# Update stage of a GNN kernel: bias scaling on ACT, node sum on POOL, DVE's update issued before the neighbour's norm

**Profiler page.** One profiled execution on the slowest core, in us unless ns is written; L12 is line 12 of the kernel. 1 busy time (PEld: TensorE's weight loads), 2 busy tenths in 40 slices (PEclk: granted clock), 3 DMA queues, 4 the chain that ended last, 5 costly groups with the idle time before them and its releaser, 6 DMA issues.

```text
span 869.3 us, 14794 instructions
## 1 busy us (share of the span) xinstructions
PE 720.7 (83%) x5068; PEld 453.8 (52%) x5068; DVE 494.1 (57%) x1433; ACT 190.1 (22%) x355; POOL 234.9 (27%) x275
## 2 busy tenths in 40 slices
PE   2288999999978996886399992899999999698864
PEld 1155555555546783455355551788555555454421
DVE  6198997999889214986433334960232021611978
ACT  6012322111112100322011100431243121442103
POOL 3010010000004667421245532360000000210897
PEclk9599999999999999896599997899999999899788
DMA  8899998999997000324347765440600000400003
GB/s 216 292 347 373 370 363 324 381 391 408 363 350 196 10 1 1 95 71 132 125 147 240 245 212 151 122 195 30 262 0 1 0 1 0 197 1 1 0 1 118
DMA packets 31136, 146.29 MB, mean 168 GB/s; under 512 B 4130, under 2 KB 4380, under 8 KB 19795
## 3 DMA queue, kind: packets, MB, share of 16 engines
q1 hardware_dynamic: 27219, 132.71, 43.3%
q0 software_dynamic: 3840, 12.59, 3.8%
HBM read 131.05 MB, written 14.23 MB: 167 GB/s over the span
## 4 chain that ended last, share of the span: by engine, by line
PE 58%; DVE 15%; DMA 13%; POOL 6%; issue 4%; ACT 2%; POOLq 1%; SPq 0%; DVEq 0%; ACTq 0%
PE psum L1381 16%; PE psum L1432 7%; DMA X<-in_edge_attr 7%; PE psum L1515 6%; DMA spare<-in_edge_attr 5%; PE psum L1643 5%; PE psum L1654 4%; DVE late L1329 4%; PE psum L1421 4%; PE psum L1704 4%; PE psum L1437 2%; DVE ln_st L941 2%; POOL W L672 2%; DVE X L1273 1%; PE psum L1595 1%
## 5 line engine op out<-in xcount | busy, mean ns | idle before, releaser
L644 POOL TENSOR_TENSOR ln_rs<-ln_ve,small 125x1 f32<-125x1 f32 x60 | 45.0, 749 | 186.4 <-DVE ln_ve L943 184.6
L1432 PE MATMUL psum<-X 128*32 128x128 f32 x1728 | 61.8, 286 | 35.8 <-DMA X<-in_edge_attr 23.7
L1008 DVE TENSOR_SCALAR spare<-U,X 128x200 bf16<-128x200 f32 x328 | 83.5, 317 | 0.0
L1432 PEld LDWEIGHTS psum<-X 128*32 128x32 f32 x1728 | 46.9, 114 | 56.4 <-DMA X<-in_edge_attr 34.4
L1515 PE MATMUL psum<-AT,hi 125*128 125x500 f32 (+1 forms) x240 | 56.1, 369 | 21.3 <-ACT hi L784 17.8
L1381 PE MATMUL psum<-HT,W 128*128 128x417 f32 (+1 forms) x192 | 67.3, 512 | 0.0
L776 ACT ACTIVATE X<-psum 128x128 f32<-128x128 f32 x81 | 22.4, 277 | 193.2 <-PE psum L1432 193.2
L1381 PE MATMUL psum<-HT,late 128*128 128x417 f32 (+1 forms) x144 | 57.4, 555 | 3.2 <-DVE late L1329 2.2
L1515 PEld LDWEIGHTS psum<-AT,hi 125*128 125x128 f32 x240 | 41.4, 198 | 30.3 <-ACT hi L784 20.3
L1003 DVE TENSOR_TENSOR spare<-U 128x500 bf16<-128x500 f32 x82 | 55.6, 678 | 0.9 <-issue 0.9
L1515 PE MATMUL psum<-AT,lo 125*128 125x500 f32 (+1 forms) x240 | 54.6, 364 | 0.2 <-DVE lo L1066 0.2
(11 more groups left out here) (256 smaller groups left out, 1307.8 us busy)
## 6 DMA issues: line engine op xcount, KB each, us to landing
X<-in_edge_attr SPq DMA_DIRECT2D x54, 1024.0 KB, 6.3
spare<-in_edge_attr SPq DMA_DIRECT2D x27, 1024.0 KB, 6.5
picked_rows<-H SPq DMA_DIRECT2D x10, 448.0 KB
W<-in_moe_w SPq DMA_DIRECT2D x8, 512.0 KB, 7.3
W<-in_w SPq DMA_DIRECT2D x2, 2048.0 KB, 10.6
late<-in_tv_w SPq DMA_DIRECT2D x1, 4096.0 KB, 14.8
W<-in_tv_w SPq DMA_DIRECT2D x1, 4096.0 KB, 12.8
U<-expert_rows SPq DMA_DIRECT2D x9, 448.0 KB
```

Source lines behind the costliest of these rows:

```text
L644: pl.tensor_tensor(o, v, minus_half[0:v.shape[0], :], ALU.pow).then_inc(inv_std_ready, 1)
L1008: nc.vector.tensor_scalar(key_hot[s][:, j, :], iota_key, keys[s][:, j:j + 1], None, ALU.is_equal)
L1432: mm = nc.tensor.matmul(psum[s][HOT * f:HOT * (f + 1), 0:P], dst_hot[s][:, j, :], edge_rows[s][:, j * D + f * P:j * D + (f + 1) * P], star ...
```

**Old kernel.**

| | before |
|---|---|
| time, median of 3 runs | 878.88 us (875.17 to 883.96) |
| profiled execution, its own time | 871.05 us |
| its span in the trace | 869.3 us |
| mean granted TensorE clock | 0.919 |
| PE busy | 720.7 us (83%) |
| DVE busy | 494.1 us (57%) |
| ACT busy | 190.1 us (22%) |
| POOL busy | 234.9 us (27%) |

**Computes.**

```python
edge_index = jnp.stack([src, dst])
...
agg = jax.ops.segment_sum(msg, tail, num_segments=num_nodes)      # msg = (node[head] + relation) @ Wm.T + bm
agg = agg / jnp.maximum(deg, 1.0)[:, None]
update_in = jnp.concatenate((node_tokens, agg), axis=-1)
update = update_in @ Wu.T + bu
out = node_tokens + jax.nn.gelu(update, approximate=False)
mean, var = jnp.mean(out, axis=-1, keepdims=True), jnp.var(out, axis=-1, keepdims=True)
return (out - mean) / jnp.sqrt(var + 1e-05) * gamma + beta
...
x = x + _L0_gnn_ref(_layernorm(x, axis=-1), edge_attr_512, edge_index, 1250, ...)
x = x + _L0_ffn_ref(_layernorm(x, axis=-1)[None], ...)            # router logits, top 2 of 8 experts
```

**Change tried.** Four things change. ACT instead of POOL multiplies `joint_b` by `has_edge`, ahead of its Gelu loop; POOL keeps the addition. DVE waits for the tables (`consts`, 11) at the first use in `hots_of` and no longer before the loop. POOL instead of DVE adds the node to the Gelu's output, under a semaphore `root_added` that DVE waits for. DVE issues the update of tile t (L1179) ahead of the statistics and the centring of tile t-1, where it stood behind them.

```diff
@@ POOL
             pl.wait_ge(side_copied, KT + 1 + TILES)
-            pl.wait_ge(degrees_known, 1)
-            for t in range(TILES + 1):
-                if t < TILES:
-                    if t >= 2:
-                        pl.wait_ge(own_ready, t - 1)
-                    pl.tensor_scalar(bias_part[t % 2], joint_b, has_edge[:, t:t + 1], None, ALU.mult).then_inc(bias_parts, 1)
-                if t >= 1:
-                    pl.wait_ge(bias_parts, t)
-                    pl.tensor_tensor(own[t - 1], own[t - 1], bias_part[(t - 1) % 2], ALU.add).then_inc(own_ready, 1)
+            for t in range(TILES):
+                pl.wait_ge(bias_parts, t + 1)
+                pl.tensor_tensor(own[t], own[t], bias_part[t % 2], ALU.add).then_inc(own_ready, 1)
...
+            def add_node(t):
+
+                pl.wait_ge(gelu_done, t + 1)
+                pl.tensor_tensor(act_out[t % 2], act_out[t % 2], H[:, t, :], ALU.add).then_inc(root_added, 1)
+
+            add_node(0)
             for t in range(TILES):
                 inv_std("update", t)
+                if t + 1 < TILES:
+                    add_node(t + 1)
                 scale_and_shift("x1", t)
@@ ACT
+            ac.wait_ge(degrees_known, 1)
+            for t in range(TILES):
+                if t >= 2:
+                    ac.wait_ge(own_ready, t - 1)
+                nc.scalar.activation(bias_part[t % 2], joint_b, ACT.Copy, scale=has_edge[:, t:t + 1]).then_inc(bias_parts, 1)
             for t in range(TILES + LAG):
                 if t < TILES:
                     emptied(ac, ("update", t))
@@ DVE
             def hots_of(g, ts):
 
                 n = len(ts)
+                if g == 0:
+                    ve.wait_ge(consts, 11)
...
             ve.wait_ge(rows_in, 16)
-            ve.wait_ge(consts, 11)
             for t in range(TILES + LAG):
                 g = act_out[(t - 1) % 2]
-                if 1 <= t <= TILES:
-                    ve.wait_ge(gelu_done, t)
-                    chain(nc.vector.tensor_tensor(g, g, H[:, t - 1, :], ALU.add))
-                    layer_norm_stats(g, t - 1)
-                    did(nc.vector.scalar_tensor_tensor(out=g, in0=g, scalar=ln_mv[:, t - 1, 0:1], in1=rows[0:TP, 1, :],
-                                                       op0=ALU.subtract, op1=ALU.mult))
                 if t < TILES:
                     job = ("update", t)
                     full(ve, job)
                     ve.wait_ge(own_ready, t + 1)
                     frees(nc.vector.scalar_tensor_tensor(out=upd[t % 2], in0=bank(job)[0:TP, :], scalar=deg_inv[:, t:t + 1],
                                                          in1=own[t], op0=ALU.mult, op1=ALU.add), job)
+                if 1 <= t <= TILES:
+                    ve.wait_ge(root_added, t)
+                    layer_norm_stats(g, t - 1)
+                    did(nc.vector.scalar_tensor_tensor(out=g, in0=g, scalar=ln_mv[:, t - 1, 0:1], in1=rows[0:TP, 1, :],
+                                                       op0=ALU.subtract, op1=ALU.mult))
```

More of the change, by code:

```diff
@@ L354, in gnn_ffn_kernel @@
         gelu_done, beta_added = sem("gelu_done"), sem("beta_added")
+        root_added = sem("root_added")
         degrees_known, bias_parts, own_ready = sem("degrees_known"), sem("bias_parts"), sem("own_ready")
```

**Effect.** The kernel now needs 0.95% more time.

The changed kernel is slower: 887.75 us, median of 20 runs (880.88 to 895.25), against 879.83 us for the kernel before (20 runs, 874.33 to 883.96). The ratio is 1.0095, with a 95% interval of 1.0074 to 1.0117: a loss of about 1%. Its profiled execution took 890.42 us, with a span of 888.7 us.

A forecast was written before the change was run, and what follows sets the result against it. It took the update stage (about 341 to 406 us) as decisive, its steady tiles paced by PE's products behind the norm's transposes. Terms: -6.8 + 5 + 1.4 - 0.7, about -1 us, so 878 us, within 871 to 885.

The forecast's parts named there:

- The start: Head of the update stage: with bias scaling on ACT, the stage should start about 6.8 us sooner.
- What the order gives back: Steady tiles: DVE needs PE's product earlier, some 0.7 us more per tile, 5 us over about seven tiles.
- one product at the lower clock: PE's products in the update stage: one takes 4.95 us instead of 3.60, giving back 1.4 us more.
- The round of two tiles: Steady update stage: two tiles take about 6.43 + 4.6 = 11.0 us instead of 9.7.
- DVE's tile: Steady update stage: node sum leaves DVE, POOL's power is no longer covered; 4.65 us per tile instead of 4.84.
- The last tile: End of the update stage: the node sum gone from DVE saves 0.7 us.
- the rival: POOL's sum runs long, delaying second powers, and PE's clock stays low: further 1 us per tile, 888 us; no separate chance.

**Why the prediction was wrong.**

The prediction was 878 us, within 871 to 885, with a chance of 0.82 for a change within 1%. The kernel took 887.75 us against 879.83, ratio 1.0095. The change did stay just within 1%, but the time lies above the range: I had the loss in the steady part at less than half of what it was.

**The main cause.** DVE's update moved ahead of the statistics of the tile before, and this makes DVE need PE's product earlier than PE's queue can give it, as the product of tile t+3 stands behind the transposes of tile t's norm. Take the stage as the time from the first product to the row index (91.43 us before, 99.37 after), and the start parts as the bias scaling on ACT with the later wait for the tables. With the start parts alone the stage took 84.91 us; with the new order added and the node sum still on DVE it took 99.55 us, as long as in the changed kernel, and the time was 886.69 us. The order costs 14.6 us of stage, the start parts give 6.5. The waits for products account for 10.7 us of the 14.6, and POOL's power, which the update no longer covers, for 4.0. With PE's products issued one step earlier and nothing else, the kernel with the new order and the sum on DVE fell from 99.55 to 89.54 us of stage, and its waits for products from 14.7 to 4.7 us. The changed kernel fell to 878.89 us and 88.65 us of stage, 10.7 us less: 8.7 us of waits, and 2.0 us because a DVE instruction was held in six tiles instead of eight (see below). That removes the loss and names its place.

**The start: right.** I gave 6.8 us; the first update came 6.61 us earlier behind the first product, and the start parts alone shortened the stage by 6.52 us (873.58 us, ratio 0.9927).

**What the order gives back: right in kind, wrong in size.** This is the step that failed. I forecast 5 us over seven tiles, and 1.4 us for one product at the lower clock, 6.4 in all. From the first update to the last tile's second scaling the changed kernel took 14.1 us more, and the waits for products alone rose by 9.4 us (1.8 to 11.2). The round of two tiles, from one update that waited for its product to the next one that did, I put at 11.0 us: 4.6 from the update to the end of the norm behind it and 6.43 from there through ACT and the transposes to the end of the product. It was 13.44 us (360.80 to 374.24). Both terms were too small. From the update to the next one, right behind the norm's statistics, were 5.65 us, not 4.6 (DVE's tile, below, says why). From there to the update that waited for the product were 7.79 us, not 6.43: the product was counted at 3.60 us, and it took 5.29. Tiles 3, 6 and 8 had slow products too, of 5.80, 4.74 and 4.07 us; the granted clock was 0.62 of 2.4 GHz in the first of these, so part of it ran at 1.2 GHz.

The lower clock alone does not make the loss. Slow products were there already: 4.95, 4.96 and 4.51 us in the kernel before, so the 1.4 us was no new cost, and three of 5.30 us with the start parts alone. Those three are together 5.1 us above the full-clock time and the four of the changed kernel 5.5, yet DVE waited for products 1.8 us behind its first update with the start parts alone and 11.2 in the changed kernel. In the old order the sum, the statistics and the centring covered them. In the new order place and clock work together: if the four products had taken 3.60 us, the waits of 8.7 us before their updates would be some 3.5 us by subtraction. That is an estimate; no run has the new order with all its products at the full clock and in their old place.

**DVE's tile: wrong.** I estimated 4.65 us instead of 4.84: the node sum of 0.72 us gone, and part of POOL's power in sight. Without a wait for a product a tile took 5.65 us (346.45 to 352.10). The missing 1.0 us is DVE's second scaling (L1186 before, L1194 after), held beside POOL's sum: 1.74 us instead of 0.74 in eight of ten tiles, 8.0 us in all. In the kernel with the earlier products, a tile in which it wasn't held took 4.66 us, so the rest of the estimate was right. I had only asked whether POOL's sum would run long, and named that as the rival; it ran 1.26 us in nine of ten tiles, and it was DVE that was held. That the rival's figure, 888 us, came out is in part luck: the low clock in it was there, the late second power was not what cost the time. An unused sum on POOL in the same place slowed the same DVE instruction to 1.61 us in the kernel with the start parts alone, and lengthened the stage by 6.75 us. The Trainium skill, page "SBUF — State Buffer", section "Who interferes with whom", says that a DVE instruction with two SBUF inputs contends with a GpSimd instruction that reads SBUF, that one with at most one SBUF input, outside certain fast modes, does not, and that the order of issue decides who blocks. By that rule the trace agrees: 1.74 us for DVE when POOL leads by 0.06 us, 1.75 us for POOL when DVE leads by 0.12 us, and no holding beside the statistics, which have one input (0.69 and 1.27 us). The held instruction ended 0.54 us behind POOL's sum (351.04 against 350.50), less than its own 0.75 us.

**How the parts add up.** From the first update to the last second scaling the changed kernel takes 14.1 us more. Products give +9.4, DVE's held scaling +8.0, power +4.0, the node sum off DVE about -7.2 (ten times 0.72) and the first tile's wait for the Gelu -0.7, together 13.5; 0.6 us is left over. The start gives -6.6 and the tail behind the second scaling +0.4, and the stage is 7.9 us longer. These are entries of a ledger and no separate prices: without the held scaling the waits for products grow (12.5 us behind the first update, with the sum on DVE), and the stage stays as long. While DVE waits for PE, the held instruction and the sum on DVE cost about the same.

**The last tile: right.** I gave 0.7 us for its missing node sum. From DVE's first instruction on that tile to its second scaling were 2.90 us before (400.29 to 403.19) and 2.19 after (417.25 to 419.44).

**What to carry to other kernels.**

Before an instruction is moved up in an in-order queue, go round the whole loop that feeds it: here norm, ACT, transposes, product and back. Its operand may come from an engine whose own queue has it behind the consumer's earlier output, and then the consumer's queue and the feeder's must move together; here one step on PE took away all 8.7 us of the waits behind the second update. Ask too what the move is to buy: even with PE moved the new order had stages of 88.65 us (sum on POOL) and 89.54 us (sum on DVE), against 82.87 and 84.91 in the old order without that move. Work moved to GpSimd is not free when it starts just ahead of a VectorE instruction with two inputs in SBUF: here it ran unheld, and held nothing, beside one that reads one input, the statistics.

**What I had not expected of the hardware.**

The holding has a sharp side. A lead of 0.06 us for POOL costs DVE 1.0 us (0.75 to 1.74), a lead of 0.12 us for DVE costs POOL 0.5 us (1.26 to 1.75), and where POOL has slack the second did not lengthen the tile. In the kernel with the earlier products the lead changed from tile to tile, in POOL's favour six times of ten, and tiles in which DVE led took about 4.67 us.

PE's clock did not follow the length of its waits. In the new order PE idled 4.22 us before the transposes and product of tile 3, and that product took 5.80 us at a granted clock of 0.62; in the kernel before PE idled 8.59 us at the same place and the product took 4.95. With the start parts alone an idle stretch of 1.99 us was followed by one of 5.30. With the products one step earlier PE idled 0.80, 1.58 and 0.58 us, and the granted clock from 353 to 373 us was 1.00; the product that came after 4.20 us of idling took 4.75 us. And with the sum on DVE and the products one step earlier a product ran at 0.68 with no idle stretch just before it, behind the routing's many small matmuls:

```profile
366.46 2.98 PE L1557 MATMUL psum<-router_w,HT 128*125 128x8 f32 x24
369.30 0.69 PE L1547 MATMUL psum<-ident,H 125*128 125x125 f32 x4
369.79 5.27 PE L1596 MATMUL psum<-W,U 128*125 128x512 f32 x8
```

So idle stretches were one thing that came before slow products, and not the only one; these traces don't say more.
